# Gelu table, paired statistics, later owners and smaller last parts in a fused MoE - mixer - MoE kernel

**Profiler page.** One profiled execution on the slowest core, in us unless ns is written; L12 is line 12 of the kernel. 1 busy time (PEld: TensorE's weight loads), 2 busy tenths in 40 slices (PEclk: granted clock), 3 DMA queues, 4 the chain that ended last, 5 costly groups with the idle time before them and its releaser, 6 DMA issues.

```text
span 531.9 us, 13160 instructions
## 1 busy us (share of the span) xinstructions
PE 386.2 (73%) x4213; PEld 356.4 (67%) x4213; DVE 416.0 (78%) x1130; ACT 312.8 (59%) x393; POOL 281.5 (53%) x297
## 2 busy tenths in 40 slices
PE   8891059999999991598748997489999999940000
PEld 8460048999989991598648987479999899930000
DVE  4698978887878999946998658868666679886786
ACT  3645829888878882441519614598888788830000
POOL 5077778872077712777000577577700577318770
PEclk9995569999999998699956999599999999995555
DMA  8945735655386641112000011347553767523221
GB/s 293 379 111 169 268 99 106 134 146 122 82 147 157 152 86 44 51 46 56 0 2 1 27 56 49 65 105 151 151 112 91 136 148 159 107 56 123 70 75 45
DMA packets 96595, 58.19 MB, mean 109 GB/s; under 512 B 63250, under 2 KB 87570, under 8 KB 96018
## 3 DMA queue, kind: packets, MB, share of 16 engines
q1 hardware_dynamic: 88340, 40.55, 29.9%
q0 software_dynamic: 8192, 16.79, 12.4%
HBM read 16.38 MB, written 28.87 MB: 85 GB/s over the span
## 4 chain that ended last, share of the span: by engine, by line
PE 45%; DVE 19%; POOL 16%; issue 9%; DMA 6%; ACT 4%; SPq 0%; DVEq 0%; ACTq 0%; POOLq 0%
POOL stage L544 10%; PE z_ps L865 7%; PE z_ps L866 7%; PE y_ps L882 7%; PE z_ps L867 7%; PE y_ps L884 7%; PE y_ps L886 7%; POOL slot_x L528 6%; DVE st L1092 2%; DMA stage<-slot_y,slots 2%; ACT xn L618 1%; PE z_ps L808 1%; DVE xn L1378 1%; DMA slot_y<-tile_y 1%; DVE halves L1152 1%
## 5 line engine op out<-in xcount | busy, mean ns | idle before, releaser
L544 POOL DMA_INDIRECT stage<-slot_y,slots x128 | 131.8, 1030 | 129.3 <-issue 76.6
L528 POOL DMA_INDIRECT slot_x<-halves,slots x128 | 141.7, 1107 | 106.6 <-DVE halves L1152 67.8
L659 ACT ACTIVATE hid<-z_ps,scales 128x1024 f32<-128x1024 f32 x92 | 102.4, 1114 | 26.6 <-PE z_ps L867 26.3
L1305 DVE SCALAR_TENSOR_TENSOR split_buf<-hid,scales,split_buf 128x1024 f16<-128x1024 f32 x46 | 59.3, 1289 | 26.2 <-ACT split_buf L663 25.8
L1305 DVE SCALAR_TENSOR_TENSOR turned<-hid,scales,turned 128x1024 f16<-128x1024 f32 x46 | 59.2, 1287 | 25.9 <-ACT turned L663 25.5
L882 PE MATMUL y_ps<-W2T,turned 128*128 x368 | 64.1, 219 | 2.4 <-DVE tile_y L1314 1.6
L882 PE MATMUL y_ps<-W2T,split_buf 128*128 x368 | 64.1, 219 | 2.3 <-DVE tile_y L1314 1.6
L884 PE MATMUL y_ps<-W2T,split_buf 128*128 x368 | 64.0, 219 | 0.0
L884 PE MATMUL y_ps<-W2T,turned 128*128 x368 | 64.0, 219 | 0.0
L886 PE MATMUL y_ps<-W2T,split_buf 128*128 x368 | 64.0, 219 | 0.0
L886 PE MATMUL y_ps<-W2T,turned 128*128 x368 | 64.0, 219 | 0.0
(11 more groups left out here) (268 smaller groups left out, 984.2 us busy)
## 6 DMA issues: line engine op xcount, KB each, us to landing
slot_y<-tile_y SPq DMA_DIRECT2D x92, 128.0 KB
slot_x<-tile_y SPq DMA_DIRECT2D x2, 2816.0 KB, 10.1
resid<-in_x SPq DMA_DIRECT2D x8, 256.0 KB, 9.8
stage<-in_W1T SPq DMA_DIRECT2D x1, 2048.0 KB, 14.6
stage<-in_W2T SPq DMA_DIRECT2D x1, 2048.0 KB, 18.1
slot_x<-halves,slots POOLq DMA_INDIRECT x128, 2.3
stage<-slot_y,slots POOLq DMA_INDIRECT x128, 2.5
vec<-in_vectors SPq DMA_DIRECT2D x1, 1024.0 KB, 11.1
```

The lines of the kernel that those rows point to most:

```text
L528: pool.indirect_dma_start(out=slot_x[g], in_=halves[:, g, j, :], in_offset=None, out_offset=bass.IndirectOffsetOnAxis(ap=slots[:, g, k, j: ...
L544: pool.indirect_dma_start(out=stage[:, g, k, j, :], out_offset=None, in_=slot_y[g], in_offset=bass.IndirectOffsetOnAxis(ap=slots[:, g, k, ...
L659: nc.scalar.activation(hid[:, half], z_ps[half][:, :, :], ACT.Gelu, scale=INV1).then_inc(gelu_done, 1)
L1305: nc.vector.scalar_tensor_tensor(hid_lo[tile.slot], hid[:, half], SH, hid_hi[tile.slot], ALU.mult, ALU.subtract).then_inc(h_ready, 1)
```

**Timings so far.**

| what | value |
|---|---|
| time, median of 3 runs (lowest to highest) | 533.16 us (528.64 to 534.27) |
| the profiled execution: its own time, its span | 533.57 us, 531.9 us |
| mean granted clock of TensorE | 0.869 |
| busy: PE, DVE, ACT, POOL | 386.2, 416.0, 312.8, 281.5 us |
| share of the chain of waits: PE, DVE, POOL, issue, DMA, ACT | 45, 19, 16, 9, 6, 4% |
| L544, gathers, 128 DMAs: busy, mean | 131.8 us, 1030 ns |
| L528, scatters, 128 DMAs: busy, mean | 141.7 us, 1107 ns |

**Task.**

```python
def moe(x):                       # 8 experts, top 2, D = 128, hidden 512
    logits = x @ Wr.T + br
    vals, idx = top_k(logits, 2)
    w = softmax(vals)
    out = 0
    for e in range(8):
        cw = sum(w * (idx == e), -1)
        out += cw[:, None] * (gelu(x @ W1[e].T + b1[e]) @ W2[e].T + b2[e])
    z = out + x
    return (z - mean(z)) * rsqrt(var(z) + 1e-12) * ln_w + ln_b

def mixer(x):
    x_conv = silu(depthwise_conv3(x @ w1.T + w1_b))
    return (state_space_scan(x_conv) * silu(x @ v1.T + v1_b)) @ w2.T + w2_b

x = x + 0.5 * moe(layernorm(x))   # x: 8 sequences x 512 tokens x 128
x = x + mixer(layernorm(x))
x = x + 0.5 * moe(layernorm(x))
```

**Patch.** More products of ones stand at the very start (10 for 7), and 8 new ones ahead of the mixer of group 1. A Gelu of one element is issued after the last Exp ahead of each tile stage. The statistics of ("x", 2) and ("a", 1) are found in one chain of instructions on arrays of twice the width. The owners of the tiles of runs 1 and 3, the projections and the shares move from ahead of the tiles into the tiles' steps. The chain for ("c", 0) moves behind the last two evictions of the first tile stage. In the mixer of group 1 the ranks of run 2 and ScalarE's work are put in another order. More quarters of ("c", 0) and ("c", 2) are normed on ScalarE. The last group is gathered, normed and stored in parts of 4, 4, 4, 2 and 2 steps in place of 4, 4, 4, 4.

```diff
+PARTS = [(0, 4), (4, 8), (8, 12), (12, 14), (14, 16)]
-norms = [..., ("c", 1), ("a", 1), ("x", 2), ("x", 3), ("c", 2)]
-norms += [("c", 3, k) for k in range(QUADS)]
+norms = [..., ("c", 1), ("x", 2), ("a", 1), ("x", 3), ("c", 2)]
+norms += [("c", 3, part) for part in range(len(PARTS))]
...
-        VECTOR_NORMED = [(("c", 0), 0), (("c", 0), 1), (("a", 0), 0), (("a", 0), 1), (("c", 1), 0), (("a", 1), 0)]
-        VECTOR_NORMED += [(("c", 2), 0), (("c", 2), 1)] + [(("c", 3, k), k) for k in range(QUADS)]
+        VECTOR_NORMED = [(("c", 0), 0), (("a", 0), 0), (("a", 0), 1), (("c", 1), 0), (("a", 1), 0)]
...
GpSimd, gather(r):
-                for quad in range(QUADS):
+                for part, (low, high) in enumerate(PARTS):
                     for k in range(2):
-                        for j in range(4 * quad, 4 * quad + 4):
+                        for j in range(low, high):
...
ScalarE:
+            def load_gelu():
+                nc.scalar.activation(gelu_probe[:, :], ones[0:1, 0:1], ACT.Gelu)
...
             exp_gap(1)
+            load_gelu()
             wait_unit(act, ("logits", 1))
-            act.wait_ge(owner_ready, GROUPS)
...
-            apply_norm(("a", 1), 1, 2)
+            apply_norm(("a", 1), 1)
             copy_turned("aT", 1, 0)
+            apply_norm(("a", 1), 2)
             copy_turned("aT", 1, 1)
+            copy_turned("aT", 1, 2)
             apply_norm(("a", 1), 3)
-            copy_turned("aT", 1, 2)
+            silu_gates(1, 0)
             copy_turned("aT", 1, 3)
-            for k in (0, 1):
-                apply_norm(("x", 2), k)
-                split_high(2, k)
-            for k in (0, 1, 2):
-                silu_gates(1, k)
+            apply_norm(("x", 2), 0)
+            split_high(2, 0)
+            silu_gates(1, 1)
+            copy_conv(1, 1)
+            silu_gates(1, 2)
+            apply_norm(("x", 2), 1)
+            split_high(2, 1)
+            silu_gates(1, 3)
+            copy_conv(1, 2)
             apply_norm(("x", 2), 2)
             split_high(2, 2)
-            copy_conv(1, 1)
-            silu_gates(1, 3)
+            copy_conv(1, 0)
             apply_norm(("x", 2), 3)
             split_high(2, 3)
-            copy_conv(1, 2)
-            copy_conv(1, 0)
             copy_conv(1, 3)
...
             exp_gap(3)
+            load_gelu()
             wait_unit(act, ("logits", 3))
-            act.wait_ge(owner_ready, RUNS)
...
TensorE:
-            warm_up(7)
+            warm_up(10)
...
-            for k in range(QUADS):
+            wait_bank(pe, ("aT", 1, 0))
+            warm_up(8, bank(("aT", 1, 0)))
+            for k in (0, 1, 2):
                 turn_normed("aT", 1, ("a", 1), k)
-            for k in (0, 1, 2):
+            for k in (0, 1):
                 gate_product(1, k)
             ranks(2)
+            turn_normed("aT", 1, ("a", 1), 3)
             conv(1, 1)
-            gate_product(1, 3)
+            for k in (2, 3):
+                gate_product(1, k)
...
VectorE (find_scale holds the 19 instructions of the old find_norm, on whatever slices it is given):
+            def find_two_norms(key, other, eps):
+                n = norms.index(key)
+                find_scale(st[:, :], mean[:, :], var[:, :], t2[:, :], rstd[:, n:n + 2], shift[:, n:n + 2], eps).then_inc(stats_ready, 2)
+                dve.wait_ge(stats_ready, n + 2)
...
             def step(r, i, tile, e, before):
                 split_hidden(tile)
                 if before is not None:
                     take_result(*before)
+                if r % GROUPS == 0 and i == 0:
+                    place_owners(r + 1)
+                if r == 0 and 17 <= i < 20:
+                    finish_projections(i - 17)
+                if r == 0 and i >= 20 and i < 22 or r == 2 and 12 <= i < 14:
+                    find_shares(r + i % 2)
...
             def tiles(first):
-                rest = run_pair(dve, first, step, start_run)
-                if first == 0:
-                    find_norm(("c", 0), LN_EPS_FFN)
-                for tile, e in rest:
+                for tile, e in run_pair(dve, first, step, start_run):
                     take_result(tile, e)
-                if first != 0:
-                    find_norm(("c", 2), LN_EPS_FFN)
+                find_norm(("c", 2 * (first // GROUPS)), LN_EPS_FFN)
...
-            place_owners(1)
-            find_shares(0)
-            find_shares(1)
-            dve.wait_ge(rest_in, 16 * REST_LOADS)
-            (the two subtractions, two halvings and three products of the projections)
             tiles(0)
...
             add_mixed(0, 3)
-            find_norm(("a", 1), LN_EPS_BLOCK)
+            measure(("x", 2), 3)
+            split_ones(2)
+            find_two_norms(("x", 2), ("a", 1), LN_EPS_BLOCK)
             apply_norm(("a", 1), 0)
-            measure(("x", 2), 3)
-            find_norm(("x", 2), LN_EPS_BLOCK)
-            split_ones(2)
             choose(2)
-            split_low(2, 0, 1)
             place_slots(2)
-            split_low(2, 2, 3)
+            split_low(2, 0)
             place_owners(2)
             add_out_bias(1)
+            split_low(2, 1, 2, 3)
...
-            place_owners(3)
-            find_shares(2)
-            find_shares(3)
             tiles(GROUPS)
...
-            for k in range(QUADS):
-                collect(3, [k])
-                measure(("c", 3), k)
-                find_norm(("c", 3, k), LN_EPS_FFN)
-                apply_norm(("c", 3, k), k)
-                scale_rows(("c", 3, k), k)
-                add_rows(1, k)
-                dve.sem_inc(x_final, 1)
+            for part in range(len(PARTS)):
+                finish_part(part)      # the same seven calls, on the steps of the part
```

More of the change, by code:

```diff
@@ L173, in build @@
         t1 = sb("t1", [P, STEPS])
+        gelu_probe = sb("gelu_probe", [1, 1])
         lg = sb("lg", [P, EXPERTS, STEPS])
@@ L240, in build @@
         scattered = [sem(f"scattered{g}") for g in range(GROUPS)]
-        gathered = [[[sem(f"gathered{g}_{quad}_{k}") for k in range(2)] for quad in range(QUADS)] for g in range(GROUPS)]
+        gathered = [[[sem(f"gathered{g}_{part}_{k}") for k in range(2)] for part in range(len(PARTS))]
+                    for g in range(GROUPS)]
         stage_used = sem("stage_used")
@@ L269, in mixer_start @@
         def mixer_start(g):
-            return units(g, ("aT", ALL), ("v", (0, 1, 2)), ("conv", (1,)), ("v", (3,)), ("conv", (2, 0, 3)),
-                         ("cT", (0, 1, 2)), ("u", (0, 1)), ("cT", (3,)), ("u", (2, 3)), ("y", ALL))
+            if g == 0:
+                first = units(g, ("aT", ALL), ("v", (0, 1, 2)), ("conv", (1,)), ("v", (3,)))
+            else:
+                first = units(g, ("aT", (0, 1, 2)), ("v", (0, 1))) + [("ranks", 2)]
+                first += units(g, ("aT", (3,)), ("conv", (1,)), ("v", (2, 3)))
+            return first + units(g, ("conv", (2, 0, 3)), ("cT", (0, 1, 2)), ("u", (0, 1)), ("cT", (3,)), ("u", (2, 3)),
+                                 ("y", ALL))
         def mixer_end(g):
@@ L278, in mixer_end @@
                     + units(r, ("xT", (0,))) + units(g, ("o", (3,))) + units(r, ("xT", (1, 2, 3))) + [("logits", r)])
[L280 to L283, removed]
+        for g in range(GROUPS):
+            aux += mixer_start(g) + mixer_end(g)
+        aux.append(("ranks", 3))
         aux_index = {key: n for n, key in enumerate(aux)}
@@ L314, in token_rows @@
             return ap[g * TOKENS:(g + 1) * TOKENS, :].rearrange("(p j) d -> p j d", p=P)
-        VECTOR_NORMED = [(("c", 0), 0), (("c", 0), 1), (("a", 0), 0), (("a", 0), 1), (("c", 1), 0), (("a", 1), 0)]
-        VECTOR_NORMED += [(("c", 2), 0), (("c", 2), 1)] + [(("c", 3, k), k) for k in range(QUADS)]
+        VECTOR_NORMED = [(("c", 0), 0), (("a", 0), 0), (("a", 0), 1), (("c", 1), 0), (("a", 1), 0)]
         SCALAR_NORMED = [(("x", 0), k) for k in range(QUADS)] + [(("x", 1), k) for k in range(QUADS)]
-        SCALAR_NORMED += [(("c", 0), 2), (("c", 0), 3), (("a", 0), 2), (("a", 0), 3)]
+        SCALAR_NORMED += [(("c", 0), k) for k in (1, 2, 3)] + [(("a", 0), 2), (("a", 0), 3)]
         SCALAR_NORMED += [(("c", 1), k) for k in (1, 2, 3)] + [(("a", 1), k) for k in (1, 2, 3)]
         SCALAR_NORMED += [(("x", 2), k) for k in range(QUADS)] + [(("x", 3), k) for k in range(QUADS)]
-        SCALAR_NORMED += [(("c", 2), 2), (("c", 2), 3)]
+        SCALAR_NORMED += [(("c", 2), k) for k in range(QUADS)]
         def norm_steps(key):
-            return slice(4 * key[2], 4 * key[2] + 4) if len(key) == 3 else slice(0, STEPS)
+            return slice(*PARTS[key[2]]) if len(key) == 3 else slice(0, STEPS)
         def norm_width(key):
@@ L337, in wait_normed, with wait_gathered, parts_of @@
                     eng.wait_ge(signal, order.index((key, quad)) + 1)
-        def wait_gathered(eng, g, times, quads=range(QUADS), picks=(0, 1)):
-            for quad in quads:
+        def wait_gathered(eng, g, times, parts=range(len(PARTS)), picks=(0, 1)):
```

(111 more changed lines are left out.)

21 lines of the change are left out of this document (8 added, 13 removed).

**Predicted.** Two TensorE tile stages, joined by stretches paced by GpSimd's serial scatters and gathers or short VectorE chains. -2.5 - 1.5 - 0.8 + 1.2 + 0.2 = -3.4 us from 533.16, perhaps -1 more for clock: 529.0 us, range 522.5 to 534.5.

**After the run.** The edit saved 0.81% of the run time.

The changed kernel takes 527.89 us (median of 20 runs, 525.93 to 530.21) and the kernel before 533.75 us (20 runs, 528.64 to 536.14). The ratio of the changed kernel to the kernel before is 0.9919, 95% interval 0.9901 to 0.9937. The profiled execution of the changed kernel has a span of 526.2 us, against 531.9 us. These lines are its page: span, busy time, granted clock in 40 slices, shares of the chain of waits by engine.

The account below looks back on a forecast made before the run.

Parts of the forecast that it names:

- The start: Products of ones at the kernel's start: clock already 1.00 there in the profile, so more of them change nothing; 0.
- The chain behind the last evictions: End of first tile stage: statistics put behind the last two evictions let the second gather open sooner; about -2.5 us.
- The middle: Before the second stage's scatter: one statistics chain saves nearly 3 us, eight new products (some 3.5 us) delay turns; -1.5 us.
- The late mixer of group 1: Strongest slower case: eight products delay the turns, this mixer ends 3 us later, the tail loses 2 us; 536 us.
- The Gelu table: Both tile stages: the 1.28 us load leaves the path, but owners hold up VectorE's second split; -0.8 us.
- the 0.4 us per stage: Gain claimed to remain in each tile stage from the earlier table load, after the owners' delay on VectorE.
- The tail: Last group: two parts of 2 need another 3.0 us chain, less 1.85 us of gather waiting; about +1.2 us.
- the further chain: Last group on VectorE: the extra chain of 3.0 us for two parts of 2, with less waiting to hide it.

**Why the prediction was right, and where it was not.**

The time lies in the predicted range; the forecast was 529.0 us, a gain of 4.2 us, where the medians give 5.9 and the ratio of 0.9919 gives 4.3 us. The main cause of the gain is that three short serial stretches that set the end became shorter: the logits products of run 0 at the start, the statistics that stood ahead of the last evictions of the first tile stage, and the statistics of the middle. With these three put back into the changed kernel together the ratio to the kernel before rose from 0.9919 to 0.9974, two thirds of the gain. What each of them gives alone is less sure. The start comes out largest: with ten products of ones in place of seven, and nothing else, the kernel before fell by 1.3 us (ratio 0.9976), and with seven put back the changed kernel rose by 1.1 us by the ratios and 1.5 by the medians. The rest of the gain is what the other parts come to together; of these, the new order of the ranks and of ScalarE's work, the norms moved to ScalarE and the projections were not put back by themselves.

**The start, forecast at 0: the step that failed.** The prediction read a granted clock of 1.00 for the start and gave three more products of ones nothing to do. But the 32 logits products took 6.83 us in that profile and 3.71 us in the changed kernel's, and in the same profile the 32 equal products of run 1 took 3.72 us, so TensorE was at half speed at the start, whatever the clock's row said. With VectorE idle for 3.7 us ahead of the choice, that was on the path to the first scatter. The duration of a product was the row to read. The Trainium skill, page "TensorE: Matmul & The Clock Gate", section "Seeing it yourself", says that clock events in traces have been seen to be unreliable; here the trace holds no clock record at all ahead of 37.02 us, and the row prints 1.00 there beside 6.83 us. The one pair of traces overstates the effect in turn: in two more executions the unchanged kernel took 3.64 and 6.83 us for these products, with times of 529.58 and 536.88 us. The runs' 1.1 to 1.5 us are the mean over that chance, 2.9 us a single draw.

**The chain behind the last evictions, forecast at -2.5 us.** The mechanism is right: the second gather starts 2.7 us earlier against the loop's last eviction (5.72 us behind it, 8.38 before). Its worth was over-sized. The chain of waits of before follows that gather, but VectorE's statistics and norm and the mixer's own TensorE work were only a little less late; once the gather was sooner they set the pace, and 0.7 us were left at the end of the mixer of group 0 (0.6 to 1.2 over all traces). By time, the kernel with the chain put ahead again took 529.22 us against 527.89; that difference of 1.3 us, 0.4 by the ratios, is not clear of noise.

**The middle, forecast at -1.5 us.** From the last addition of the first mixer to the scatter the old order takes 21.7 us in four executions and the changed kernel 20.21: -1.5 us, as forecast, but the same middle took 21.42 us in an execution whose gate products (the mixer's products that stand ahead of the ranks) were slow. The parts of it were not as forecast. The choice of experts starts 2.85 us sooner, but VectorE then waits 2.7 us for the ranks, so that one chain in place of two is worth 0.3 to 0.9 us in the traces, and with two chains put back the kernel took 527.97 us, no longer than as changed. The eight products of ones do delay the turns, as was said. Quicker gate products follow them in four of six traces that have them (1.06 us in place of 1.9 each); without them the stretch took 20.25 us and the kernel 528.52 us, no difference that the runs resolve. The late mixer of group 1 that was the strongest way to a slower kernel did not come about: its last addition came at 316.82 us, 3.2 us sooner than before.

**The Gelu table, forecast at -0.8 us.** The load left the path in both stages, and the owners took its place, as forecast, but nothing remained of the 0.4 us per stage. With the owners found ahead of the tiles again the kernel took 525.54 us, 2.35 us less than as changed by the medians, and the two tile stages were 0.8 and 1.0 us shorter in its trace, so that the owners' place costs about what the two loads of 1.28 us give. The Trainium skill, page "ScalarE activation tables: per-element evaluation and per-set limits", section "What a function is on this engine", puts two functions of different sets 1283 ns apart; the trace agrees with 1.28 us.

**The tail, forecast at +1.2 us.** From the start of the last group's gather to VectorE's end it is 53.77 us in the changed trace and 53.27 in the trace before (53.1 in the mean of four executions of the old tail, 54.0 over seven of the new one), +0.9 us, and the last store, half as large, ends 0.25 us sooner. So the sum is near, but its terms are not: the further chain costs more, 2.1 us from the end of the third quarter on (10.9 us before, 13.0 as changed, in the means), and the first three quarters end 1.2 us sooner, for which no cause was tried. No run put the four equal parts back, so this term rests on the traces.

The sum came out near by luck, because errors with both signs met: the start was missed by 1.1 to 1.5 us, the moved chain was over-sized by about as much, and the Gelu term brought nothing. About 0.5 us of the lead, in the scatter that feeds the second stage (42.7 to 43.0 us from its start to its landing in the executions with the new middle, 43.3 to 43.5 with the old), has no cause that was tried.

**What to carry to other kernels.**

Where one engine's clock can change, read it from the duration of equal instructions, not from the row of the clock alone, and take more than one execution before a stretch is priced: the same start cost 3.6 or 6.8 us by chance. A wait that ends last on the chain is worth only its distance to the wait that ends next; look for that one before the whole of it is booked. And before work is moved into a loop that is full, see whether the engine idles just ahead of the loop: here finding the owners cost nothing while VectorE waited for the scatter, and some 2 us between the first tiles of the two stages (1.8 in the traces, 2.35 by the medians).

**What was not expected of the hardware.**

The program of the kernel before, unchanged, has executions of 529.58 and 536.88 us on the same chip, and most of the difference stands before the first Gelu, at 73.56 and 80.15 us. The first scatter parts by 4.0 us with the logits' 3.64 and 6.83 us. The Trainium skill, page "TensorE: Matmul & The Clock Gate", section "What's actually happening", says that the number of products at the low clock changes from run to run for the same kernel; these two executions agree.

Eight products of ones, 3.76 us long each time, were followed by two groups of gate products of 1.06 and 1.06 us in four executions, and of 1.91 and 1.88, and of 1.65 and 1.92, in two others.

The granted clock stands at 1.00 in the windows of the kernel before from 0 to 36 us, while the 32 logits products took 6.83 us at 9.39 and, for run 1, 3.72 us at 36.93. The trace's first clock record lies at 37.02 us. The view prints 1.00 wherever there is no record, so at the start of a trace its clock column says nothing until the first record.
